# Both cross attentions get their inputs a stage ahead, gates of gated attention formed by ScalarE, turned context ahead of head masks

## Chip, cores and metric

The kernel runs on one core of one Trainium2 chip, as one launch. The metric is the device time of that launch in microseconds (us). Before the change three runs gave 2463.61, 2465.62 and 2470.04 us, so the median is 2465.62 us.

## What is computed

A decoder of two layers works on 32 x 128 = 4096 tokens of width 256, with 16 heads of 16. Each layer has a self attention, a cross attention on a context of the same shape and an expert network, and each of them ends in a residual and a layer norm.

```python
# layer 0: gated linear attention, all 128 tokens of a batch as a scan
gate = sigmoid(x @ Wg.T + bg)
S = g_t * S + k_t v_t ;  y_t = q_t S            # q, k = elu(.) + 1
x = layernorm(x + y @ Wo.T)
# cross attention, in both layers
q, k, v = x @ Wq + bq, ctx @ Wk + bk, ctx @ Wv + bv
x = layernorm(x + softmax(q k / sqrt(16)) v @ Wo + bo)
# experts (top 4 of 8); layer 1: window attention over 128 keys, cross attention, experts (1 of 8)
```

## The kernel before

**Stages.** The launch is a row of stages: `gated_attention` (ga), `cross_attention` (L0x), router and experts of layer 0, a norm, `window_attention` (wa), `cross_attention` again (L1x), router and experts of layer 1. Each stage opens its own semaphores, tiles and a block with one instruction stream for each engine (`open_stage`, line 91). When it closes, all engines meet at a barrier and its semaphores are cleared, so nothing of a stage runs beside the stage ahead of it.

**Tiling.** A stage walks over 16 pairs p of 128-token tiles. Within each engine's stream the order of the work is written out by hand in a function `step(p, ...)`, and engines meet only through semaphores: `after(engine, sem, count)` (line 39) is a wait, `.then_inc` the signal. An engine takes its own instructions strictly in that order, so a wait holds up everything behind it on that engine. The steps of different engines for the same p overlap and work on neighbouring pairs.

**Split numbers.** Every product of float32 numbers is three float16 products (`product`, line 251). So each operand is split: ScalarE (ACT) writes the high part with a copy, then GpSimd (POOL) or VectorE (DVE) writes the low part with a subtraction. For weights this is `Weights` (line 292): `load` (SyncE's queue, SP), `high` (ACT, line 306), `low` (POOL, line 310).

**Gated attention.** Each pair has four halves (two tiles times eight heads). For each, TensorE (PE) spreads the gates over the partitions (`spread_gates`, line 712), DVE turns them into a decay matrix with a scan (line 633) and multiplies the scores with it (line 639), ACT and POOL split the result (lines 526, 451), and PE multiplies it with the values. The gates of pair p+1 are made in step p: ACT writes tanh (line 521), and DVE's `gates` (lines 619 to 625) makes 0.5 tanh + 0.5 in a PSUM tile, sets the first token's gate to zero, casts it to float16 and forms the remainder `gate_parts`. After `half(p, 1)` DVE runs `gates(p + 1)`, then `tail_xT_low(p - 2)` (line 232), then `half(p, 2)`.

**Cross attention.** For each quarter of a pair PE makes first scores in a tile A (line 1123), DVE reduces them to a negated maximum (line 1018), PE subtracts it within the scores S (line 1138), and ACT takes the exponential twice, in float32 and float16 (lines 963, 964). A has one buffer for its two halves: the second half waits until DVE has reduced the first. ACT also masks the float16 queries for four heads (`split_q`, line 947), casts the turned context (`ctxT_hi`, line 969) and applies the layer norm (line 185). DVE follows `ctxT_hi` with `ctxT_lo` (line 1051), and right behind it stands the maximum that PE's second half of A needs. At the head of the stage SP loads the biases, four weights and the first two context pairs, ACT and POOL split them, and PE waits for each split before it projects.

Of the kernel before, what the change touches and what calls it, by code (L numbers as in the profile page):

```python
# [12 lines left out]
P = 128  # L13
# [278 lines left out]
class Weights:  # L292


    def __init__(self, sem, sb, shapes):
        self.raw = [sb(f"w{n}_raw", shape) for n, shape in enumerate(shapes)]
# [44 lines left out]
def gated_attention(nc, mem, spare_rows, x, xT0, wq, wk, wv, wo, wg, bg, diagonals_in, head_rows_in):  # L341


    with ExitStack() as ctx:
        sem, sb, ps = open_stage(nc, ctx, "ga")
        WQ, WK, WV, WG, WO = range(5)
        w = Weights(sem, sb, [[P, DB, D]] * 3 + [[P, DB, GROWS], [P, DB, D]])
        b_g, half_bg = sb("bg", [GROWS, 1]), sb("half_bg", [GROWS, 1])
# [12 lines left out]
        gtanh = sb("gtanh", [GROWS, 2, P])  # L361
# [16 lines left out]
        gate = MK[0:GROWS, 1, :].rearrange("g (j t) -> g j t", j=2)  # L378
# [22 lines left out]
        def _(sp):  # L401
# [22 lines left out]
            w.load(sp, WO, wo)  # L424
            over_pairs_deep(sp, step)
# [6 lines left out]
        def _(pool):  # L432
# [21 lines left out]
            def step(p, k, u, before, more):  # L454
                att_lo(p, 0)
                if more:
                    q_lo(p + 1, 1 - u)
                att_lo(p, 1)
                if more:
                    split_q(p + 1, 1 - u)  # L460
                att_lo(p, 2)
                if more:
                    k_lo(p + 1, 1 - u)
                if more >= 2:
                    x_lo(p + 2, u)
                att_lo(p, 3)
                if before:
                    tail_shift(pool, mem, tl, p - 1)
# [16 lines left out]
        def _(act):  # L485
# [93 lines left out]
            tanh_g(0)  # L579
            v_hi(0, 0)  # L580
# [14 lines left out]
        def _(dve):  # L595
# [55 lines left out]
            def step(p, k, u, before, more):  # L651
# [4 lines left out]
                half(p, 1)  # L656
                if more:
                    gates(p + 1, 1 - u)
                if before >= 2:
                    tail_xT_low(dve, mem, tl, p - 2, MT[:])  # L660
# [8 lines left out]

            dve.memset(zero_rows[:], 0.0).then_inc(zero_ready, 1)  # L670
# [13 lines left out]
        def _(pe):  # L684
# [6 lines left out]
            def proj_k(p, u):  # L691
                after(pe, g_ready, p)
# [108 lines left out]
def cross_attention(nc, mem, tag, ctxT_in, wq, wk, wv, wo, bq, bk, bv, bo):  # L801
# [4 lines left out]
    with ExitStack() as ctx:  # L806
        sem, sb, ps = open_stage(nc, ctx, tag)
        WQ, WK, WV, WO = range(4)
        w = Weights(sem, sb, [[P, DB, D]] * 4)
        b_q, b_k = sb("bq", [P, DB]), sb("bk", [P, DB])  # L810
        b_v, b_o = sb("bv", [P, D]), sb("bo", [P, D])
        ct = [sb(f"ct{u}", [P, DB, PT]) for u in range(2)]
        cc = [parts(sb, f"cc{u}", [P, DB, PT]) for u in range(2)]
# [20 lines left out]
        bias_loaded = sem("bias_loaded")  # L834
        ct_loaded = [sem(f"ct_loaded{u}") for u in range(2)]
        ct_high, ct_low, ones_ready, xb_ready = (sem(n) for n in ("ct_high", "ct_low", "ones_ready", "xb_ready"))
# [11 lines left out]
        def _(sp):  # L848
            def load(p, k, u):
                after(sp, ct_low, p - 1)  # L850
                sp.dma_start(ct[u][:], ctxT_in[:, :, pair_tokens(p)]).then_inc(ct_loaded[u], 16)
# [7 lines left out]
            for dst, src in ((b_q, bq), (b_k, bk), (b_v, bv.to_broadcast([P, D])), (b_o, bo.to_broadcast([P, D]))):  # L859
                sp.dma_start(dst[:], src).then_inc(bias_loaded, 16)  # L860
            w.load(sp, WQ, wq)
            w.load(sp, WK, wk)
            load(0, 0, 0)
            w.load(sp, WV, wv)
            w.load(sp, WO, wo)
            load(1, 0, 1)
# [12 lines left out]
        def _(pool):  # L879
# [17 lines left out]
            def step(p, k, u, before, more):  # L897
# [3 lines left out]
                if more:  # L901
                    ct_lo(p + 1, 1 - u)
# [13 lines left out]
            w.low(pool, WQ)  # L916
            w.low(pool, WK)
            ct_lo(0, 0)
            w.low(pool, WV)
            pool.wait_ge(q_low, 2)  # L920
            split_q(0, 0)
            w.low(pool, WO)
            pool.wait_ge(bias_loaded, 16 * 4)
# [6 lines left out]
        def _(act):  # L930
# [40 lines left out]
            def step(p, k, u, before, more):  # L971
# [12 lines left out]
                exp(p, 1)  # L984
                if more:
                    split_q(p + 1, 1 - u, (0, 1))
                if before:
                    ctxT_hi(p - 1)
# [26 lines left out]
        def _(dve):  # L1015
# [71 lines left out]
            dve.wait_ge(bias_loaded, 16 * 4)  # L1087
# [15 lines left out]
        def _(pe):  # L1103
# [1031 lines left out]
def window_attention(nc, mem, w_qkv, w_out, b_out):  # L2135


    with ExitStack() as ctx:
        sem, sb, ps = open_stage(nc, ctx, "wa")
        WQ, WK, WO = range(3)  # L2140
        w = Weights(sem, sb, [[P, DB, D]] * 3)
        b_o = sb("bo", [P, D])
# [27 lines left out]
        def _(sp):  # L2170
# [3 lines left out]
            w.load(sp, WO, w_out)  # L2174

# [9 lines left out]
        def _(pool):  # L2185
# [19 lines left out]
        def _(act):  # L2205
# [12 lines left out]
            def step(p, k, u, before, more):  # L2218
# [3 lines left out]
                if more:  # L2222
                    softmax(p + 1)
                if more >= 2:
# [226 lines left out]
def decoder(nc, a, out):  # L2451
    with ExitStack() as ctx:
# [32 lines left out]
        def context_layer(tag):  # L2485
            weights = (by_block(a[f"{tag}_xattn_{n}"]) for n in ("Wq", "Wk", "Wv", "Wo"))
            cross_attention(nc, mem, f"{tag}x", ctxT, *weights, a[f"{tag}_xattn_bq"],
                            a[f"{tag}_xattn_bk"], row(a[f"{tag}_xattn_bv"]), row(a[f"{tag}_xattn_bo"]))
# [15 lines left out]
        def first_layer():  # L2504
            gated_attention(nc, mem, spare_rows, a["x"].rearrange("b p d -> p b d"), by_block(a["xT"]),
                            *(by_block(a[f"L0_attn_{n}"]) for n in ("Wq", "Wk", "Wv", "Wo", "Wg")),
                            a["L0_attn_bg"],
                            a["diagonals"].rearrange("p (h t) -> p h t", h=HH),
                            a["head_rows"].rearrange("p (h t) -> p h t", h=H))
            context_layer("L0")  # L2510

        def second_layer():
            norm_of_rows(nc, mem, "n0", x_kept, None)
            window_attention(nc, mem, by_block(a["L1_attn_w_qkv"]), by_block(a["L1_attn_w_out"]),
                             row(a["L1_attn_b_out"]))
            context_layer("L1")
# [45 lines left out]
```

## Time and profile before

| | |
|---|---|
| profiled execution, its own time | 2464.77 us |
| span from first to last instruction | 2463.0 us |
| median of three runs | 2465.62 us |
| PE busy | 1970.0 us (80%) |
| DVE busy | 1512.1 us (61%) |
| ACT busy | 1316.7 us (53%) |
| POOL busy | 1264.4 us (51%) |

The shares are means over stages with different limits. A row of the timeline gives start, duration, engine, line, operation and tiles; in brackets stands how long the engine had been idle and whose signal ended that. "x2" means that two instructions are merged in the row. Consecutive instructions of one engine overlap a little, so a start can lie before the end of the one ahead.

### The profile page before, as it was taken

The numbers are of one execution on the slowest core, as the hardware profiler recorded it, in microseconds if no ns is written. First come the engines' busy times: TensorE is split into PE (matmuls) and PEld (weight loads), VectorE is DVE, ScalarE is ACT, GpSimd is POOL, SyncE is SP. The second block draws the span as 40 slices with busy tenths as digits, with TensorE's granted clock in tenths as the row PEclk, the third lists the DMA queues.
The fourth block names the chain that finished last, engine by engine and source line by source line (L and its number), as shares of the span: only waits on it lengthen the run. The fifth ranks groups of instructions, "written<-read, shape, count | busy, mean of one in ns | idle before, by whom it ended". The sixth has DMA issues, their size and how long they took to land. (4 is left out here: it accounts for less than half of the span.)

```text
span 2463.0 us, 61114 instructions
## 1 busy us (share of the span) xinstructions
PE 1970.0 (80%) x21420; PEld 1596.1 (65%) x21421; DVE 1512.1 (61%) x2852; ACT 1316.7 (53%) x2225; POOL 1264.4 (51%) x1236
## 2 busy tenths in 40 slices
PE   5877776899855799999999999947959899701696
PEld 3555544667632579999999998936846676501585
DVE  5999984777739543434434434356847777576665
ACT  4666645788733544444444444425647878520354
POOL 4777754666610345545545545432236666450585
PEclk8999977999968899999999999968979999855798
DMA  2111101010044423223223233230010000170221
GB/s 75 40 39 38 38 22 48 28 34 26 22 146 162 144 42 51 48 48 52 46 49 52 46 50 50 44 79 29 34 56 27 27 26 30 45 245 4 58 79 37
DMA packets 111920, 136.30 MB, mean 55 GB/s; under 512 B 11644, under 2 KB 100351, under 8 KB 111808
## 3 DMA queue, kind: packets, MB, share of 16 engines
q0 software_dynamic: 31680, 48.25, 10.7%
q1 hardware_dynamic: 71328, 77.33, 9.6%
q10 hardware_dynamic: 8800, 9.18, 1.1%
q8 instruction: 75, 1.23, 0.2%
q14 instruction: 37, 0.30, 0.0%
HBM read 77.56 MB, written 42.21 MB: 49 GB/s over the span
## 5 line engine op out<-in xcount | busy, mean ns | idle before, releaser
L1818 POOL DMA_INDIRECT x_kept<-L_y,L_token x142 | 252.9, 1781 | 366.5 <-DVE L_gate L1940 209.2
L255 PE MATMUL L_HB<-L_xT_hi,L_up_hi 128*128 128x256 f16 x1320 | 362.5, 275 | 6.2 <-DVE L_xT_lo L1928 6.0
L255 PE MATMUL L_YB<-L_down_hi,L_hT_hi 128*128 x1320 | 359.9, 273 | 6.3 <-DVE L_r L1959 5.1
L256 PE MATMUL L_HB<-L_xT_lo,L_up_hi 128*128 128x256 f16 x1320 | 362.4, 275 | 0.0
L257 PE MATMUL L_HB<-L_xT_hi,L_up_lo 128*128 128x256 f16 x1320 | 362.2, 274 | 0.0
L257 PE MATMUL L_YB<-L_down_hi,L_hT_lo 128*128 x1320 | 359.8, 273 | 0.0
L256 PE MATMUL L_YB<-L_down_lo,L_hT_hi 128*128 x1320 | 359.8, 273 | 0.0
L1934 DVE TENSOR_TENSOR L_hT_lo<-L_h,L_hT_hi 128x512 f16<-128x512 f32 x330 | 226.4, 691 | 205.4 <-ACT L_hT_hi L1895 205.4
L1788 POOL DMA_INDIRECT L_rows<-gated_rows,L_token x188 | 189.5, 1008 | 251.5 <-POOLq L100 111.2
L1885 ACT ACTIVATE L_xT_hi<-L_XB 128x512 f16<-128x512 f32 x94 | 55.8, 594 | 414.0 <-PE L_XB L1837 413.9
L1894 ACT ACTIVATE L_h<-L_HB 128x512 f32<-128x512 f32 x330 | 197.0, 597 | 117.0 <-PE L_HB L257 102.9
L1979 DVE TENSOR_SCALAR L_y<-L_YB,L_gate 128x256 f32<-128x256 f32 x142 | 62.2, 480 | 248.7 <-PE L_YB L257 243.0
L1895 ACT ACTIVATE L_hT_hi<-L_HB 128x512 f16<-128x512 f32 x330 | 195.5, 592 | 0.0
L451 POOL TENSOR_TENSOR ga_attc_lo<-ga_att,ga_attc_hi 128x1024 f16<-128x1024 f32 x64 | 136.4, 2131 | 80.0 <-ACT ga_attc_hi L526 80.0
L633 DVE TENSOR_TENSOR_SCAN ga_decay<-ga_GB,ga_diagonals 128x1024 f32<-128x1024 f32 x64 | 146.1, 2282 | 3.4 <-PE ga_GB L712 1.7
L255 PEld LDWEIGHTS L_YB<-L_down_hi,L_hT_hi 128*128 128x128 f16 x1320 | 129.1, 98 | 24.2 <-issue 9.4
L255 PEld LDWEIGHTS L_HB<-L_xT_hi,L_up_hi 128*128 x1320 | 130.1, 99 | 21.8 <-issue 6.9
L257 PEld LDWEIGHTS L_HB<-L_xT_hi,L_up_lo 128*128 x1320 | 130.1, 99 | 15.9
L256 PEld LDWEIGHTS L_HB<-L_xT_lo,L_up_hi 128*128 x1320 | 130.1, 99 | 15.8
L256 PEld LDWEIGHTS L_YB<-L_down_lo,L_hT_hi 128*128 128x128 f16 x1320 | 129.1, 98 | 14.9
L257 PEld LDWEIGHTS L_YB<-L_down_hi,L_hT_lo 128*128 128x128 f16 x1320 | 129.2, 98 | 14.8
L875 POOL TENSOR_TENSOR L1x_probc_lo<-L1x_prob,L1x_probc_hi 128x1024 f16<-128x1024 f32 x32 | 68.2, 2133 | 93.2 <-ACT L1x_probc_hi L964 93.2
(467 smaller groups left out, 6078.5 us busy)
## 6 DMA issues: line engine op xcount, KB each, us to landing
gated_rows<-L_x ACTq DMA_DIRECT2D x2, 4224.0 KB, 18.4
x_kept<-L_x SPq DMA_DIRECT2D x2, 4096.0 KB
r_raw<-in_L_ffn_W SPq DMA_DIRECT2D x16, 512.0 KB
r_raw<-in_L_ffn_up_w SPq DMA_DIRECT2D x10, 512.0 KB
r_raw<-in_L_ffn_down_w SPq DMA_DIRECT2D x10, 512.0 KB
ga_xt<-in_xT SPq DMA_DIRECT2D x16, 256.0 KB, 2.8
ga_xb<-in_x SPq DMA_DIRECT2D x16, 256.0 KB, 2.7
L_x<-ga_xn SPq DMA_DIRECT2D x16, 256.0 KB, 2.5
```

Of the source, the lines that this page charges most:

```text
L255: pe.matmul(out, s_hi, m_hi, start=start, stop=False)
L256: pe.matmul(out, s_hi, m_lo, start=False, stop=False)
L257: return pe.matmul(out, s_lo, m_hi, start=False, stop=stop)
L451: pool.tensor_tensor(att_cut[n % 2].lo[:], att[n % 2][:], att_cut[n % 2].hi[:], ALU.subtract)\
L633: dve.tensor_tensor_scan(decay[n % 2][:].rearrange("p h t -> p (h t)"), GB[:].rearrange("p h t -> p (h t)"), diagonals[:].rearrange("p h t ...
L875: eng.tensor_tensor(prob_cut[n % 2].lo[:], prob[n % 2][:], prob_cut[n % 2].hi[:], ALU.subtract)\
L1788: pool.indirect_dma_start(rows[u][:, t, :], None, gated_rows, token(s, t)).then_inc(rows_loaded[u], 16)
L1818: pool.indirect_dma_start(x_rows, token(s, t), y[s % RING][:, t, :], None, compute_op=ALU.add).then_inc(added, 16)
L1894: act.activation(h32[g % 2][:], bank[:], gelu)
L1895: act.activation(hT[u % 2].hi[:, 2 * g:2 * g + 2, :], bank[:], gelu).then_inc(h_high, 1)
L1934: dve.tensor_tensor(hT[u % 2].lo[:, 2 * g:2 * g + 2, :], h32[g % 2][:], high, ALU.subtract)\
L1979: done = dve.tensor_scalar(y[u][:, t, :], YB[:, t, 0:D], gate[u][:, t, :], None, ALU.mult)
```

## The change

Three things are done.

1. A new class `ContextInputs` holds weights, biases and the first two context pairs of a cross attention. It is opened around the stage ahead (ga for L0x, wa for L1x). That stage's SP loads them once its own weights are split, into the raw tiles of these weights, and its ACT and POOL split them in the last steps, where work for a following pair is missing. Loads, splits and their waits go from the head of `cross_attention`. Its first masks of the queries stand behind the first cast of the keys. The new class has semaphores of its own, so each layer has one more clearing and barrier.
2. In gated attention ACT forms the gate and its float16 copy (`gate_halves`) in an SBUF tile, whose first token is set to zero once; DVE keeps only the remainder. `gate_halves(p + 1)` stands behind `att_hi(p, 1)` on ACT, and DVE's `gates(p + 1)` behind `tail_xT_low(p - 2)`.
3. In cross attention ACT's `ctxT_hi(p - 1)` stands ahead of the first two head masks `split_q(p + 1, ..., (0, 1))`.

```diff
+class ContextInputs:
...
+    def load(self, sp, owner):
+        sp.wait_ge(owner.lo_done, len(owner.cut))
+        for n in range(4):
+            self.w.load(sp, n, self.sources[n])
+        for u in range(2):
+            sp.dma_start(self.ct[u][:], self.ctxT_in[:, :, pair_tokens(u)]).then_inc(self.ct_loaded[u], 16)
+        for dst, src in self.biases:
+            sp.dma_start(dst[:], src).then_inc(self.bias_loaded, 16)
+    def high(self, act, numbers):
+        for n in numbers:
+            if n < 4:
+                self.w.high(act, n)
+            else:
+                act.wait_ge(self.ct_loaded[n - 4], 16)
+                act.activation(self.cc[n - 4].hi[:], self.ct[n - 4][:], ACT.Copy).then_inc(self.ct_high, 1)
+                act.wait_ge(self.bias_loaded, 16 * len(self.biases))
+    def low(self, pool, numbers):
+        for n in numbers:
+            if n < 4:
+                self.w.low(pool, n)
+            else:
+                pool.wait_ge(self.ct_high, n - 3)
+                pool.tensor_tensor(self.cc[n - 4].lo[:], self.ct[n - 4][:], self.cc[n - 4].hi[:], ALU.subtract)\
+                    .then_inc(self.ct_low, 1)
...
@@ gated_attention, SP, then POOL's step @@
             w.load(sp, WO, wo)
+            upcoming.load(sp, w)
...
                 if more:
                     q_lo(p + 1, 1 - u)
+                else:
+                    upcoming.low(pool, (0, 1))
                 att_lo(p, 1)
                 if more:
                     split_q(p + 1, 1 - u)
+                else:
+                    upcoming.low(pool, (2, 3))
                 att_lo(p, 2)
                 if more:
                     k_lo(p + 1, 1 - u)
+                else:
+                    upcoming.low(pool, (4, 5))
@@ gated_attention, ACT @@
+            def gate_halves(p):
+                after(act, gtanh_done, p + 1)
+                after(act, g_ready, p)
+                act.activation(gate[:, :, 1:P], gtanh[:, :, 1:P], ACT.Copy, bias=0.5, scale=0.5)\
+                    .then_inc(gate_done, 1)
+                after(act, gate_done, p + 1)
+                act.activation(gate_hi[:], gate[:], ACT.Copy).then_inc(gate_cast, 1)
...
                 if more:
                     exp_q(p + 1)
                     exp_k(p + 1)
+                else:
+                    upcoming.high(act, (0, 1))
...
                 att_hi(p, 1)
                 if more:
+                    gate_halves(p + 1)
+                if more:
                     k_hi(p + 1, 1 - u)
                     split_q(p + 1, 1 - u, (0, 1))
+                else:
+                    upcoming.high(act, (2, 3, 4, 5))
@@ gated_attention, DVE @@
             def gates(p, u):
-                after(dve, gtanh_done, p + 1)
-                dve.tensor_scalar(gate, gtanh[:], 0.5, 0.5, ALU.mult, ALU.add).then_inc(gate_done, 1)
-                after(dve, gate_done, p + 1)
-                dve.memset(gate[:, :, 0:1], 0.0).then_inc(gate0_done, 1)
-                after(dve, gate0_done, p + 1)
-                dve.tensor_copy(gate_hi[:], gate[:]).then_inc(gate_cast, 1)
                 after(dve, gate_cast, p + 1)
...
                 half(p, 1)
-                if more:
-                    gates(p + 1, 1 - u)
                 if before >= 2:
                     tail_xT_low(dve, mem, tl, p - 2, MT[:])
+                if more:
+                    gates(p + 1, 1 - u)
                 half(p, 2)
@@ cross_attention, ACT @@
                 exp(p, 1)
-                if more:
-                    split_q(p + 1, 1 - u, (0, 1))
                 if before:
                     ctxT_hi(p - 1)
+                if more:
+                    split_q(p + 1, 1 - u, (0, 1))
                 exp(p, 2)
...
-            w.high(act, WQ)
-            w.high(act, WK)
-            ct_hi(0, 0, 0)
-            act.wait_ge(bias_loaded, 16 * 4)
             q_hi(0)
+            k_hi(0, 0)
             split_q(0, 0, range(HG))
-            w.high(act, WV)
-            k_hi(0, 0)
-            w.high(act, WO)
-            ct_hi(1, 0, 1)
@@ cross_attention, PE @@
             pe.wait_ge(ones_ready, 4)
-            pe.wait_ge(w.lo_done, WQ + 1)
             proj_q(0)
-            pe.wait_ge(w.lo_done, WK + 1)
             proj_k(0, 0)
-            pe.wait_ge(w.lo_done, WV + 1)
             proj_v(0, 0)
-            pe.wait_ge(w.lo_done, WO + 1)
@@ window_attention, SP, POOL's step, ACT's step @@
             w.load(sp, WO, w_out)
+            upcoming.load(sp, w)
...
                     add_bias(p + 1, 1 - u)
+                else:
+                    upcoming.low(pool, range(6))
...
                     softmax(p + 1)
+                else:
+                    upcoming.high(act, (2, 3, 4, 5))
+                if more == 1:
+                    upcoming.high(act, (0, 1))
```

## Rows read from the trace of the kernel before

**Rows 1.** Busy us by stretch: PE, PEld, DVE, ACT, POOL; then PEclk, DMA, GB/s

```profile
30.00:340.00 310.00, 246.93 (x3163) 172.69 (x3162) 294.23 (x323) 206.15 (x336) 233.28 (x219) 0.96 0.10 34
385.00:675.00 290.00, 257.49 (x3688) 196.09 (x3685) 211.74 (x394) 225.69 (x340) 189.24 (x200) 0.98 0.08 26
```

**Rows 2.** Waits of DVE in L0x, then L1x: total us, times, longest

```profile
DVE L0x_ctxT_lo L1051 <- ACT L0x_ctxT_hi L969: 28.3, 14, 2.1
...
DVE L1x_ctxT_lo L1051 <- ACT L1x_ctxT_hi L969: 29.5, 15, 2.1
```

**Rows 3.** Timeline of ACT, L0x: start us, us, engine, line, operation, tiles [idle before]

```profile
533.27 1.34 ACT L947 ACTIVATE L0x_q_heads_hi<-L0x_q_hi,const 128x512 f16<-128x512 f16 x2
534.50 0.60 ACT L969 ACTIVATE L0x_ctxT_hi<-L0x_MT 128x512 f16<-128x512 f32 x1
...
539.38 1.02 ACT L963 ACTIVATE L0x_prob<-L0x_S 128x1024 f32<-128x1024 f32 x1 [0.71 <-PE L0x_S L1138]
```

**Rows 4.** Timeline of DVE, then PE, in the same pair

```profile
535.13 0.69 DVE L1051 TENSOR_TENSOR L0x_ctxT_lo<-L0x_MT,L0x_ctxT_hi 128x512 f16<-128x512 f32 x1 [2.06 <-ACT L0x_ctxT_hi L969]
535.74 0.68 DVE L1018 TENSOR_REDUCE L0x_neg_max<-L0x_A 128x4 f16<-128x512 f32 x1
...
536.48 0.39 PE L1123 MATMUL L0x_A<-L0x_kT_hi,L0x_q_heads_hi 64*128 64x128 f16 x4 [1.04 <-DVE L0x_neg_max L1018]
```

**Rows 5.** Timeline of POOL, PE, ACT, DVE at the head of L0x

```profile
376.02 0.46 POOL L915 MEMSET L0x_v_lo<- 128x32 f16 x1
...
384.47 0.37 PE L255 MATMUL L0x_MP<-L_xT_hi,L0x_w_hi 128*128 128x256 f16 x1 [11.22 <-POOL L0x_w_lo L310]
...
388.45 2.56 ACT L947 ACTIVATE L0x_q_heads_hi<-L0x_q_hi,const 128x512 f16<-128x512 f16 x4
...
392.27 0.88 DVE L1031 SCALAR_TENSOR_TENSOR L0x_kT_lo<-L0x_MP,L0x_bk,L0x_kT_hi 128x256 f16<-128x256 f32 x2 [2.87 <-ACT L0x_kT_hi L953]
...
396.61 0.39 PE L1123 MATMUL L0x_A<-L0x_kT_hi,L0x_q_heads_hi 64*128 64x128 f16 x2 [1.75 <-POOL L0x_w_lo L310]
```

**Rows 6.** Timeline of DVE, POOL, PE from wa to L1x

```profile
1822.73 0.69 DVE L232 TENSOR_TENSOR L_xT_lo<-wa_XB,L_xT_hi 128x512 f16<-128x512 f32 x1 [4.49 <-ACT L_xT_hi L227]
...
1824.63 0.46 POOL L915 MEMSET L1x_v_lo<- 128x32 f16 x1
...
1832.81 0.37 PE L255 MATMUL L1x_MP<-L_xT_hi,L1x_w_hi 128*128 128x256 f16 x1 [10.74 <-POOL L1x_w_lo L310]
```

**Rows 7.** Timeline of DVE in one pair of gated attention

```profile
304.48 1.23 DVE L639 TENSOR_TENSOR ga_att<-ga_S,ga_decay 128x1024 f32<-128x1024 f32 x1
305.62 0.41 DVE L619 TENSOR_SCALAR ga_MK<-ga_gtanh 64x256 f32<-64x256 f32 x1
...
306.65 0.47 DVE L625 SCALAR_TENSOR_TENSOR ga_gate_parts<-ga_gate_hi,const,ga_MK 64x256 f16<-64x256 f16 x1
307.28 0.69 DVE L232 TENSOR_TENSOR L_xT_lo<-ga_MT,L_xT_hi 128x512 f32 x1 [0.15 <-DVE ga_gate_parts L625]
307.88 2.28 DVE L633 TENSOR_TENSOR_SCAN ga_decay<-ga_GB,ga_diagonals 128x1024 f32<-128x1024 f32 x1
```

**Rows 8.** Timeline of ACT in the same pair of gated attention

```profile
302.05 0.37 ACT L530 ACTIVATE ga_ctxn<-ga_O 128x256 f32<-128x256 f32 x1
...
303.81 0.46 ACT L521 ACTIVATE ga_gtanh<-ga_MK,ga_half_bg 64x256 f32<-64x256 f32 x1
...
305.74 1.06 ACT L526 ACTIVATE ga_attc_hi<-ga_att 128x1024 f16<-128x1024 f32 x1 [0.39 <-DVE ga_att L639]
306.70 0.61 ACT L513 ACTIVATE ga_kT_hi<-ga_kfeat 128x512 f16<-128x512 f32 x1
```

**Rows 9.** Timeline of POOL: last pair of ga, head of L0x, end of wa

```profile
346.58 2.13 POOL L451 TENSOR_TENSOR ga_attc_lo<-ga_att,ga_attc_hi 128x1024 f16<-128x1024 f32 x1 [1.87 <-ACT ga_attc_hi L526]
...
383.17 2.27 POOL L310 TENSOR_TENSOR L0x_w_lo<-L0x_w_raw,L0x_w_hi 128x512 f16<-128x512 f32 x2 [6.68 <-ACT L0x_w_hi L306]
...
1818.32 0.19 POOL L174 TENSOR_TENSOR wa_minus_mean<-const,wa_moments 128x2 f32<-128x2 f32 x1 [6.93 <-DVE wa_moments L159]
```

More of the change, by code:

```diff
@@ L292, with __init__ @@
 class Weights:
-    def __init__(self, sem, sb, shapes):
-        self.raw = [sb(f"w{n}_raw", shape) for n, shape in enumerate(shapes)]
+    def __init__(self, sem, sb, shapes, raw=True):
+        self.raw = [sb(f"w{n}_raw", shape) for n, shape in enumerate(shapes)] if raw else []
         self.cut = [parts(sb, f"w{n}", shape) for n, shape in enumerate(shapes)]
@@ L347, in gated_attention @@
         w = Weights(sem, sb, [[P, DB, D]] * 3 + [[P, DB, GROWS], [P, DB, D]])
+        upcoming.w.raw = [w.raw[n] for n in (WQ, WK, WV, WO)]
         b_g, half_bg = sb("bg", [GROWS, 1]), sb("half_bg", [GROWS, 1])
@@ L360, in gated_attention @@
         v_cut = [parts(sb, f"v{u}", [P, 2, D]) for u in range(2)]
-        gtanh = sb("gtanh", [GROWS, 2, P])
+        gtanh, gate = sb("gtanh", [GROWS, 2, P]), sb("gate", [GROWS, 2, P])
         gate_hi = sb("gate_hi", [GROWS, 2, P], F16)
@@ L579, in _ @@
             tanh_g(0)
+            act.wait_ge(gate0_done, 1)
+            gate_halves(0)
             v_hi(0, 0)
@@ L656, in step @@
                 half(p, 1)
+                if before >= 2:
+                    tail_xT_low(dve, mem, tl, p - 2, MT[:])
                 if more:
                     gates(p + 1, 1 - u)
-                if before >= 2:
-                    tail_xT_low(dve, mem, tl, p - 2, MT[:])
                 half(p, 2)
@@ L668, in step @@
                     residual(p - 1, k + u - 1, 1 - u)
+            dve.memset(gate[:], 0.0).then_inc(gate0_done, 1)
             dve.memset(zero_rows[:], 0.0).then_inc(zero_ready, 1)
@@ L691, in proj_k @@
             def proj_k(p, u):
-                after(pe, g_ready, p)
+                after(pe, gtanh_done, p)
                 project_T(pe, MK, w.cut[WK], blocks_of(xc[u])).then_inc(k_done, 1)
@@ L808, in cross_attention @@
         WQ, WK, WV, WO = range(4)
[L809 to L813, printed above, removed]
+        w, ct, cc = given.w, given.ct, given.cc
+        b_q, b_k, b_v, b_o = given.b_q, given.b_k, given.b_v, given.b_o
+        ct_loaded, ct_high, ct_low = given.ct_loaded, given.ct_high, given.ct_low
         xb = [sb(f"xb{u}", [P, 2, D]) for u in range(2)]
@@ L832, in cross_attention @@
         MT = ps("MT", [P, 2, PT])
-        bias_loaded = sem("bias_loaded")
-        ct_loaded = [sem(f"ct_loaded{u}") for u in range(2)]
-        ct_high, ct_low, ones_ready, xb_ready = (sem(n) for n in ("ct_high", "ct_low", "ones_ready", "xb_ready"))
+        ones_ready, xb_ready = sem("ones_ready"), sem("xb_ready")
         q_done, k_done, v_done = (sem(n) for n in ("q_done", "k_done", "v_done"))
@@ L857, in step @@
                     tail_send_x(sp, mem, tl, p - 2)
[L859 to L866, printed above, removed]
             over_pairs_late(sp, step)
@@ L900, in step @@
                 v_lo(p, u)
-                if more:
+                if more and not (isinstance(p, int) and p == 0):
                     ct_lo(p + 1, 1 - u)
@@ L984, in step @@
                 exp(p, 1)
+                if before:
+                    ctxT_hi(p - 1)
                 if more:
                     split_q(p + 1, 1 - u, (0, 1))
-                if before:
-                    ctxT_hi(p - 1)
                 exp(p, 2)
@@ L2504, in first_layer @@
         def first_layer():
[L2505 to L2510, printed above, removed]
+            with ExitStack() as ahead:
+                given = context_inputs(ahead, "L0")
+                gated_attention(nc, mem, spare_rows, a["x"].rearrange("b p d -> p b d"), by_block(a["xT"]),
+                                *(by_block(a[f"L0_attn_{n}"]) for n in ("Wq", "Wk", "Wv", "Wo", "Wg")),
+                                a["L0_attn_bg"],
+                                a["diagonals"].rearrange("p (h t) -> p h t", h=HH),
+                                a["head_rows"].rearrange("p (h t) -> p h t", h=H), given)
+                cross_attention(nc, mem, "L0x", given)
         def second_layer():
             norm_of_rows(nc, mem, "n0", x_kept, None)
-            window_attention(nc, mem, by_block(a["L1_attn_w_qkv"]), by_block(a["L1_attn_w_out"]),
-                             row(a["L1_attn_b_out"]))
-            context_layer("L1")
+            with ExitStack() as ahead:
+                given = context_inputs(ahead, "L1")
+                window_attention(nc, mem, by_block(a["L1_attn_w_qkv"]), by_block(a["L1_attn_w_out"]),
+                                 row(a["L1_attn_b_out"]), given)
+                cross_attention(nc, mem, "L1x", given)
         expert_layer(0, by_block(a["L0_ffn_router_w"]), top_experts, a["L0_ffn_up_w"], a["L0_ffn_down_w"], 4 * D,
```

36 lines of the change are left out of this document (21 added, 15 removed).

## The prediction

> **What bounds the kernel now.** I first read the busy time of each engine by stretch, then the waits of the busiest engine, then the timeline of one pair, and the timeline across the ends of stages. In gated attention DVE is busy 294 of 310 us, and its pair runs from operation to operation with gaps of a tenth of a microsecond [rows 1, 7]. So there DVE is the bound, and whatever is added to or taken from its stream shows in full. In cross attention PE is busy 257 of 290 us, DVE only 212 [rows 1]. PE's one long gap in a pair is 1.04 us, in front of the second half of A, and DVE's maximum ends it; that maximum stands right behind `ctxT_lo`, for which DVE had itself been waiting 2.06 us on ACT [rows 4]. The list of waits shows that this is no single case: 28.3 us in 14 waits in L0x, 29.5 us in 15 in L1x, so 2 us in nearly every pair [rows 2]. At the head of each cross attention PE stands still for about 11 us until the first split weight is there [rows 5, 6]. The change aims at all three places, and leaves the experts alone.
>
> **Turned context ahead of the masks.** ACT ran two masks (1.34 us) at 533.27 and `ctxT_hi` at 534.50 [rows 3]. Swapped, `ctxT_hi` begins 1.23 us sooner, so `ctxT_lo` and the maximum can, too. PE's gap of 1.04 us is shorter than that; at most it goes whole, and some 0.1 us of issue stays, so PE could gain 0.9. What is late next is ACT: it runs the same work in the same total, and ahead of its last exponential of the pair it has only 0.71 us of idle time [rows 3], about 0.82 with the 0.11 by which its instructions overlap (533.27 + 1.34 less 534.50). Once PE comes more than that sooner, ACT sets the pace: its chain starts from the exponential of the pair before, through POOL and the layer norm, and nothing in it gets shorter. I take 0.8 us a pair, with 0.7 and 0.9 as ends. The first two masks move back by about 0.5 us and the last two not at all, as ACT's total is the same; PE reads all four only in the next pair. The pairs that gain are those with the long wait: 28.3 us are thirteen waits of 2.06 and one of 1.5, and for the last pair there is no mask to pass [rows 2, 4]. 2 stages x 13 x 0.8 = 20.8 us less (18.2 to 23.4).
>
> **Heads of the cross attentions.** L0x: PE can now start when POOL's last memset ends, at 376.48, instead of 384.47: 8.0 us. The steps behind keep their lengths, but PE's 1.75 us in front of the first scores, a wait for the split of the fourth weight, goes as well [rows 5]. The four masks now stand behind the first cast of the keys, which is over where `kT_lo` starts, 392.27; 2.56 us of masks end at 394.83, and PE reached its wait at 394.86 [rows 5]: just in time, so 9.7 us less, with 7.5 as the weak end, where those masks or the clock of the first projections keep PE. L1x: 1832.81 less 1825.09 is 7.7 us [rows 6]; PE's second wait is not shown there, so 7.7, with 7.0 and 9.7 as ends. Sum 17.4 us.
>
> **What pays for that.** The ten loads go out at the start of the stages ahead, behind their own weights; SP's first loads of later pairs queue behind them, but ACT and DVE want these only a whole step later. ACT's copies take the place of work for a following pair. In the last pair of ga, POOL's idle time ahead of an `att_lo` is 1.87 us, and two low splits are 2.27 [rows 9]; they come three times and push the last `att_lo` back by some 0.7 us (0 to 1.2), which the end of ga follows. In wa all six, 3 x 2.27 = 6.8 us, lie in 6.93 us of idle time [rows 9]: nothing, 0.3 at worst. Each layer gets one more clearing and barrier. From the last work of wa (1823.42) to the end of L1x's first memsets is 1.7 us, with block, clearing, barrier and memsets in it [rows 6]; one more clearing and barrier alone is at most 1.2 (1.67 less the last memset's 0.46) and at least nothing, I take half: two are 1.2 us more.
>
> **Gates.** DVE loses three operations, 305.62 to 306.65: 1.03 us a pair [rows 7]. If nothing waited, 15 pairs would bring 15 us. But the two ACT operations that replace them stand behind `att_hi(p, 1)`, which waits for the very product (`att`) that DVE has just finished. Call the end of that product A (305.71). `att_hi` starts at A + 0.03, and the next instruction of ACT at A + 0.99 [rows 8]. An ACT operation on 64x254 is not in this trace; the nearest are 0.37 us (copy, 128x256) and 0.46 us (tanh with a bias, 64x256) [rows 8]; both new ones are plain, so I take 0.40, near the copy. The second waits for the first; with 0.04 us for each signal the cast ends at A + 1.83, and DVE starts the remainder at A + 1.87. By then `tail_xT_low` is long over (A + 0.5), so DVE stands idle for over a microsecond. With the remainder's 0.47 us and the 0.15 until its own signal is back [rows 7] the scan begins at A + 2.49, against A + 2.17 now [rows 7]. So the pair becomes **longer** by 0.3 us, as a wait on ACT takes the place of the work removed. The ends are 0.1 and 0.65: 0.37 or 0.46 us an operation, and signals of 0.03 or 0.1. The two first pairs have no `tail_xT_low` to cover part of it; their scan now begins at about A + 1.56, so they lose 0.9 each (0.75 to 1.25). 13 x 0.3 + 2 x 0.9 = 5.7 us more (2.8 to 11). On ACT the two operations push `kT_hi` and what is behind by 0.8 us; POOL and PE need those only halves later.
>
> A rule stands against this move. The rows have 0.41 us for the gate operation on DVE and 0.37 to 0.46 for its like on ACT [rows 7, 8]: about equal. The Trainium skill, "ScalarE: Activation LUTs", section "Rules for kernel authors", wants additions and multiplications on VectorE, as up to about three times faster per element in bf16. By that rule the two operations would take some 0.8 us each longer, and the sum would be 25 us smaller. What slow ACT operations would do here is rival (3), priced from rows.
>
> **Sum.** -20.8 - 17.4 + 0.7 + 1.2 + 5.7 = -30.6 us. The profiled execution took 2464.8 us (span 2463.0), 0.9 under the median of the runs. 2464.8 - 30.6 = 2434.2: I say 2434 us. All the best ends together give 40 us less, the worst 18: the forecast's own range is 2425 to 2447.
>
> **Rivals.** (1) The swap on ACT brings little, as another wait takes over at once: POOL's chain to the layer norm, or the cast of the keys, ends PE's next wait. For it speaks that ACT has just 0.71 us in hand; against it that this 0.71 us is idle time [rows 3]. With 0.2 us a pair: 15.6 less gain, 2450 us. (2) The gates come free: DVE does not wait, and saves 1.03 us a pair. It would need the cast to be done at A + 0.5, 1.3 us before the order on ACT allows; 15.4 gained and 5.7 not lost: 2413 us. (3) ACT's two operations are slow, as slow as its operation on 128x1024, 1.06 us [rows 8]: 2 x 0.66 x 15 = 20 us more, 2454 us. The two rows of like size speak against it. (4) The heads shrink by half only, since a load or split in the stage ahead holds up that stage: 2443 us. (5) Slower than before: TensorE's clock. The granted clock is 0.96 and 0.98 in the two stages [rows 1], near its upper level of 2.4 GHz; at 1.2 GHz each matmul takes about twice as long. L0x's stretch holds 257 us of PE work for its 16 pairs [rows 1], 16 us each, so each pair at the lower level costs up to 16 us, and from two of the 32 pairs on nothing is left of the gain. For it: PE idles a little longer in each gated pair. Against: in cross attention, where PE is the bound, its gaps get shorter. At three pairs: 2480 us.
>
> **How the numbers follow.** The forecast 0.71; (1) 0.11; (2) 0.05; (3) 0.03; (4) 0.04; (5) 0.03; two of (1), (3) and (4) together, 2459 to 2470, 0.03. A measurement of this kernel tells 0.3%, 7.4 us, from no change. Faster by more: the forecast and (1) to (4) alone, 0.94, less 0.01 for (3) with the worst ends: 0.93. Within: 0.04. Slower: 0.03. The range from 2424 to 2452 takes in the forecast's own, (4) and most of (1): about 0.83.
>
> **What would show it.** Right: in the gated stage DVE's remainder has an idle time of 1.2 to 1.5 us ended by ACT's cast, and a pair is 0.3 us longer; in cross attention PE's gap in front of A shrinks to 0.1 or 0.2 us, the pair is 0.8 us shorter, and ACT's 0.71 us in front of the exponential is gone; PE's first projection comes right after POOL's memsets; stage ends are half a microsecond longer. Wrong: a gated pair that is shorter than before (the gates come free), a cross pair shorter by under 0.3 us (rival 1), or a head in which PE still waits over 3 us. The sum depends most on the 26 pairs of cross attention: each 0.1 us a pair there is 2.6 us.

## The result, and the profile after the change

The changed kernel takes 2450.31 us (median of four runs, 2448.86 to 2453.64), the kernel before 2467.54 us. The ratio is 0.9933, with a 95% interval of 0.9914 to 0.9953. So it is faster, by 17 us, where the prediction said 31. The time lies within the range from 2424 to 2452 us, at its upper edge, but only because two other steps brought 6 us more than forecast. The profiled run took 2448.86 us, with a span of 2446.8 us.

Where the time went can be read from one instruction that every stage has once a pair, the residual on DVE (line 150). The view by tile gives its durations (least, median and largest ns), its first and its last start, and its shapes. First for the kernel before:

```profile
L150 DVE TENSOR_TENSOR ga_r<-ga_MT,ga_xb x16: 678/680/692, 69.3 to 367.7; 128x512 f32<-128x512 f32 x16
L150 DVE TENSOR_TENSOR L0x_r<-L0x_MT,L0x_xb x16: 679/680/692, 431.3 to 692.0; 128x512 f32<-128x512 f32 x16
L150 DVE TENSOR_TENSOR wa_r<-wa_Y,wa_xb x16: 678/681/693, 1694.4 to 1816.4; 128x512 f32<-128x512 f32 x16
L150 DVE TENSOR_TENSOR L1x_r<-L1x_MT,L1x_xb x16: 679/680/692, 1878.1 to 2141.0; 128x512 f32<-128x512 f32 x16
```

and for the changed kernel:

```profile
L150 DVE TENSOR_TENSOR ga_r<-ga_MT,ga_xb x16: 680/692/692, 75.6 to 396.2; 128x512 f32<-128x512 f32 x16
L150 DVE TENSOR_TENSOR L0x_r<-L0x_MT,L0x_xb x16: 680/682/692, 448.9 to 698.3; 128x512 f32<-128x512 f32 x16
L150 DVE TENSOR_TENSOR wa_r<-wa_Y,wa_xb x16: 680/681/692, 1702.7 to 1824.7; 128x512 f32<-128x512 f32 x16
L150 DVE TENSOR_TENSOR L1x_r<-L1x_MT,L1x_xb x16: 680/680/692, 1876.0 to 2126.3; 128x512 f32<-128x512 f32 x16
```

The differences of these starts cut the span into stretches:

| stretch | before | after | difference |
|---|---|---|---|
| start to the last residual of ga | 367.7 | 396.2 | +28.5 |
| from there to the first residual of L0x (head) | 63.6 | 52.7 | -10.9 |
| loop of L0x | 260.7 | 249.4 | -11.3 |
| experts of layer 0, norm, first pair of wa | 1002.4 | 1004.4 | +2.0 |
| loop of wa | 122.0 | 122.0 | 0 |
| last residual of wa to the first of L1x (head) | 61.7 | 51.3 | -10.4 |
| loop of L1x | 262.9 | 250.3 | -12.6 |
| rest, to the end of the span | 322.0 | 320.5 | -1.5 |

Both cross attentions gained what was forecast and a little more, 45 us in all. Gated attention gave 28.5 us of it back, where 6.4 had been expected (5.7 for the gates, 0.7 for the subtractions at its end). About 2 us of such a difference can be chance: in experiment 6 below, whose gated attention is that of the kernel before, the first and the last residual of ga start 2.3 us later than there. One pair of that stage shows how, in the timelines of DVE, POOL and ACT of the changed kernel:

```profile
330.43 0.69 DVE L232 TENSOR_TENSOR L_xT_lo<-ga_MT,L_xT_hi 128x512 f32 x1
332.24 1.70 DVE L689 SCALAR_TENSOR_TENSOR ga_gate_parts<-ga_gate_hi,const,ga_gate 64x256 f16<-64x256 f16 x1 [1.12 <-ACT ga_gate_hi L584]
334.06 2.29 DVE L697 TENSOR_TENSOR_SCAN ga_decay<-ga_GB,ga_diagonals 128x1024 f32<-128x1024 f32 x1
...
331.53 2.12 POOL L499 TENSOR_TENSOR ga_attc_lo<-ga_att,ga_attc_hi 128x1024 f16<-128x1024 f32 x1 [1.14 <-ACT ga_attc_hi L588]
...
330.40 1.06 ACT L588 ACTIVATE ga_attc_hi<-ga_att 128x1024 f16<-128x1024 f32 x1
331.36 0.40 ACT L581 ACTIVATE ga_gate<-ga_gtanh 64x254 f32<-64x254 f32 x1
331.79 0.42 ACT L584 ACTIVATE ga_gate_hi<-ga_gate 64x256 f16<-64x256 f32 x1
```

ACT does what the prediction said: 0.40 and 0.42 us an operation, and DVE stands idle for 1.12 us. But the remainder, the one gate operation left on DVE, takes 1.70 us, where it took 0.47 before [rows 7]. It ends at 333.94, 0.29 us after POOL's subtraction `att_lo` has ended (331.53 + 2.12 = 333.65). Of its two full-sized inputs one used to be in PSUM (`ga_MK` in [rows 7]); now both are in SBUF.

The other steps, in the lists of waits (total us, times, longest; two lines on PE of the kernel before, then the changed kernel), then in the changed kernel's timelines of ACT, DVE and PE in one cross pair, and of PE and POOL at the two heads:

```profile
PE L0x_A L1123 <- DVE L0x_neg_max L1018: 20.2, 33, 1.1
...
PE L1x_A L1123 <- DVE L1x_neg_max L1018: 20.5, 34, 1.1
```

```profile
PE L0x_A L1162 <- DVE L0x_neg_max L1058: 7.9, 26, 0.8
...
PE L1x_A L1162 <- DVE L1x_neg_max L1058: 7.6, 25, 0.9
...
DVE ga_gate_parts L689 <- ACT ga_gate_hi L584: 26.1, 16, 6.6
...
DVE L0x_ctxT_lo L1091 <- ACT L0x_ctxT_hi L1016: 14.9, 16, 1.8
DVE L1x_ctxT_lo L1091 <- ACT L1x_ctxT_hi L1016: 14.9, 16, 1.8
```

```profile
563.80 0.61 ACT L1016 ACTIVATE L0x_ctxT_hi<-L0x_MT 128x512 f16<-128x512 f32 x1
564.27 1.35 ACT L994 ACTIVATE L0x_q_heads_hi<-L0x_q_hi,const 128x512 f16<-128x512 f16 x2
...
569.06 1.04 ACT L1010 ACTIVATE L0x_prob<-L0x_S 128x1024 f32<-128x1024 f32 x1
...
564.44 0.69 DVE L1091 TENSOR_TENSOR L0x_ctxT_lo<-L0x_MT,L0x_ctxT_hi 128x512 f16<-128x512 f32 x1 [0.84 <-ACT L0x_ctxT_hi L1016]
...
565.43 0.53 PE L327 MATMUL L0x_S<-L0x_q_heads_hi,L0x_kT_lo 64*128 64x512 f16 x2
566.10 0.39 PE L1162 MATMUL L0x_A<-L0x_kT_hi,L0x_q_heads_hi 64*128 64x128 f16 x4
...
405.03 0.40 PE L255 MATMUL L0x_MP<-L_xT_hi,L0x_w_hi 128*128 128x256 f16 x1 [3.26 <-POOL L0x_v_lo L968]
...
1833.38 0.40 PE L255 MATMUL L1x_MP<-L_xT_hi,L1x_w_hi 128*128 128x256 f16 x1 [3.06 <-POOL L1x_v_lo L968]
...
1824.05 2.26 POOL L384 TENSOR_TENSOR L1x_cc_lo<-L1x_ct,L1x_cc_hi 128x512 f16<-128x512 f32 x2
1826.58 0.19 POOL L174 TENSOR_TENSOR wa_minus_mean<-const,wa_moments 128x2 f32<-128x2 f32 x1 [0.27 <-DVE wa_moments L159]
```

DVE's wait for the turned context fell from 2.06 to 0.84 us [rows 4]; over a whole stage it was 31.3 us in 16 waits and is 14.9 ([rows 2] cover stretches that leave out the last waits). PE's gap in front of the second half of A, 1.04 us before [rows 4], is 0.14 (565.43 + 0.53 to 566.10), and its waits for the maximum are 12.3 and 12.9 us shorter, about what the loops are. The idle time of ACT in front of the pair's last exponential (0.71, [rows 3]) is gone. PE's first projection now waits for memsets only, 3.26 and 3.06 us in place of 11.22 and 10.74 [rows 5, 6]. The six subtractions at the end of wa fit: POOL still waits 0.27 us for DVE behind them. At the end of ga the last two pairs, from the fourteenth residual to the last, take 32.0 us in place of 31.5, where 0.7 had been expected.

In the busy times by stretch (columns as in [rows 1]) the cross attention is as before, but in gated attention TensorE's granted clock has fallen from 0.96 to 0.83:

```profile
30.00:340.00 310.00, 258.41 (x2914) 172.78 (x2912) 277.00 (x252) 198.44 (x340) 213.57 (x200) 0.83 0.13 40
414.00:704.00 290.00, 265.25 (x3816) 202.36 (x3816) 222.65 (x412) 229.56 (x345) 190.06 (x202) 0.98 0.08 25
```

### The profile page after: what moved, and what is told of

Read it like the earlier page. It is cut to its first block and busy times, and to the rows that moved or that the text cites. A ratio compares the mean times of both kernels' runs of the same rounds, so it can differ in the third digit from the quotient of the medians.

```text
span 2446.8 us, 61140 instructions
## 1 busy us (share of the span) xinstructions
PE 2002.2 (82%) x21420; PEld 1610.6 (66%) x21421; DVE 1520.9 (62%) x2805; ACT 1321.8 (54%) x2257; POOL 1266.1 (52%) x1236
## 3 DMA queue, kind: packets, MB, share of 16 engines
q0 software_dynamic: 31680, 48.25, 10.9%
q8 instruction: 75, 1.23, 0.2%
## 6 DMA issues: line engine op xcount, KB each, us to landing
gated_rows<-L_x ACTq DMA_DIRECT2D x2, 4224.0 KB, 18.5
```

## Experiments

The first four ask why the remainder takes 1.70 us and what that costs; the last three size the parts of the change.

**1. The gate tile back in PSUM.** Only the gate tile changes its place, with what this needs: ACT still makes it, the zero of the first token comes from the tanh tile (set to -1 there once), and PE's key projection waits for the remainder again, as the gate lies in its tile MK.

```diff
-        gtanh, gate = sb("gtanh", [GROWS, 2, P]), sb("gate", [GROWS, 2, P])
+        gtanh = sb("gtanh", [GROWS, 2, P])
...
+        gate = MK[0:GROWS, 1, :].rearrange("g (j t) -> g j t", j=2)
...
-                act.activation(gate[:, :, 1:P], gtanh[:, :, 1:P], ACT.Copy, bias=0.5, scale=0.5)\
+                act.activation(gate, gtanh[:], ACT.Copy, bias=0.5, scale=0.5)\
...
-                after(pe, gtanh_done, p)
+                after(pe, g_ready, p)
```

> The changed kernel, with the gate tile alone moved back to PSUM: ScalarE still forms it and its float16 copy, in the same places of its order; the zero of the first token comes from a tanh tile whose first token is set to -1 once, so no instruction is added to the loop, and the key projection waits for the remainder as it did before the change. Theory 1 (the remainder on DVE, which now has two inputs in SBUF, waits until POOL's subtraction att_lo, which reads SBUF too, has ended): the remainder falls from 1.70 to about 0.5 us in 15 pairs, the gated pair from about 22.2 to about 21.0 us, and the time by 15 x 1.2 = 18 us to 2432 us (2427 to 2437). Theory 2 (what costs is that DVE waits 1.1 to 1.9 us in each pair for ScalarE's float16 gate; a shorter remainder is only waited for elsewhere): the time stays within 5 us of the changed kernel's 2449 to 2450 us. Theory 3 (two SBUF inputs are slow by themselves, POOL or not): the same 2432 us as theory 1.

Measured: 2423.64 us, ratio 0.9836 (0.9819 to 0.9854). The remainder in the query by tile (least, median and largest ns), a pair of DVE and POOL, and the residual of ga:

```profile
L690 DVE SCALAR_TENSOR_TENSOR ga_gate_parts<-ga_gate_hi,const,ga_MK x16: 471/472/473, 25.5 to 332.5; 64x256 f16<-64x256 f16 x16
...
332.51 0.47 DVE L690 SCALAR_TENSOR_TENSOR ga_gate_parts<-ga_gate_hi,const,ga_MK 64x256 f16<-64x256 f16 x1 [1.21 <-ACT ga_gate_hi L585]
...
331.88 2.13 POOL L500 TENSOR_TENSOR ga_attc_lo<-ga_att,ga_attc_hi 128x1024 f16<-128x1024 f32 x1 [1.41 <-ACT ga_attc_hi L589]
...
L150 DVE TENSOR_TENSOR ga_r<-ga_MT,ga_xb x16: 678/680/692, 71.3 to 373.1; 128x512 f32<-128x512 f32 x16
```

POOL's `att_lo` runs from 331.88 to 334.01, right across the remainder, and the remainder takes 0.47 us all the same. DVE's wait for ACT is as long as ever (1.21 us), so theory 2 falls: the wait was there, but it was not what cost the 23 us. The last residual of ga starts 373.1 us in, 5.4 us later than before the change, against 6.4 forecast. Of the 23.1 us won in this stage 15 x 1.23 = 18.5 are the remainder itself. The other 4.6 lie in small gaps of the loop (2.7 us) and ahead of its first residual (1.9); the last two pairs are equally long, 32.0 us, in both. TensorE's granted clock in the first stretch is 0.90 here against 0.83, but that the clock is their cause was not tried. Per pair, from the second to the fourteenth residual, the kernel before takes 20.53 us, the changed one 22.17, this one 20.73.

**2. Both inputs in SBUF, POOL out of the way.** Theory 3, that two SBUF inputs are slow by themselves, is still open.

```diff
                 att_lo(p, 0)
...
+                if more:
+                    after(pool, g_ready, p + 2)
                 att_lo(p, 1)
```

> The changed kernel, gate in SBUF, with one wait added on POOL: its subtraction att_lo(p, 1) starts only when DVE's remainder for pair p+1 is done, so the two never run at once. Theory 1 (the remainder waits for POOL's instruction): the remainder takes about 0.5 us with both inputs in SBUF as they are; att_lo starts about 1.2 us later than now, and the scan about 1.2 us earlier; time 2432 us if the later att_lo is waited for by nobody, up to 2450 us if TensorE waits for it as long as was won. Theory 2 (ScalarE's order): the remainder takes about 0.5 us too, but the time stays at 2449 us or above. Theory 3 (two SBUF inputs slow by themselves): the remainder stays at 1.7 us, and since att_lo then starts 2.4 us later than now the time is 2450 to 2475 us.

Measured: 2432.94 us, ratio 0.9866 (0.9842 to 0.9890).

```profile
L691 DVE SCALAR_TENSOR_TENSOR ga_gate_parts<-ga_gate_hi,const,ga_gate x16: 475/476/509, 25.7 to 336.0; 64x256 f16<-64x256 f16 x16
...
336.56 2.12 POOL L499 TENSOR_TENSOR ga_attc_lo<-ga_att,ga_attc_hi 128x1024 f16<-128x1024 f32 x1 [2.68 <-DVE ga_gate_parts L691]
```

The same instruction on the same SBUF tiles takes 0.48 us when POOL waits for it. Theory 3 falls. What made it slow is the POOL instruction beside it. The time is at the lower end of what was expected, so the later `att_lo` is little waited for.

**3. POOL's subtraction in two halves.** Does DVE share with POOL, or wait until its instruction ends?

```diff
             def att_lo(p, n):
                 after(pool, att_high, 4 * p + n + 1)
+                if n == 1:
+                    cut, half = att_cut[1], HH // 2
+                    pool.tensor_tensor(cut.lo[:, 0:half], att[1][:, 0:half], cut.hi[:, 0:half], ALU.subtract)
+                    pool.tensor_tensor(cut.lo[:, half:], att[1][:, half:], cut.hi[:, half:], ALU.subtract)\
+                        .then_inc(att_low, 1)
+                    return
```

> The changed kernel, with POOL's subtraction att_lo(p, 1) made in two instructions of half the width (some 1.1 us each in place of one of 2.12 us), started at the same time. It asks what the remainder waits for. If DVE's instruction waits until the POOL instruction under way has ended, it gets its turn at the boundary of the two halves: the remainder takes 0.5 to 1.0 us in place of 1.70, the second half of att_lo may be later by some 0.3 us, and the time falls by 15 x 0.7 to 1.2 = 10 to 18 us, to 2432 to 2440 us. If the two share the SBUF in turns, element by element, and the remainder is slow as long as POOL works, it keeps about 1.7 us and the time stays at 2449 us (within 5). If two SBUF inputs are slow by themselves: 1.7 us and 2449 us as well.

Measured: 2434.33 us, ratio 0.9878 (0.9860 to 0.9896).

```profile
L695 DVE SCALAR_TENSOR_TENSOR ga_gate_parts<-ga_gate_hi,const,ga_gate x16: 508/726/729, 26.0 to 337.5; 64x256 f16<-64x256 f16 x16
...
337.52 0.73 DVE L695 SCALAR_TENSOR_TENSOR ga_gate_parts<-ga_gate_hi,const,ga_gate 64x256 f16<-64x256 f16 x1 [1.28 <-ACT ga_gate_hi L590]
...
336.81 1.16 POOL L501 TENSOR_TENSOR ga_attc_lo<-ga_att,ga_attc_hi 128x512 f16<-128x512 f32 x1 [1.41 <-ACT ga_attc_hi L594]
337.93 1.34 POOL L502 TENSOR_TENSOR ga_attc_lo<-ga_att,ga_attc_hi 128x512 f16<-128x512 f32 x1
...
358.23 1.15 POOL L502 TENSOR_TENSOR ga_attc_lo<-ga_att,ga_attc_hi 128x512 f16<-128x512 f32 x1
```

The first half ends at 337.97, the remainder at 338.25, 0.28 us later; in the changed kernel it came 0.29 us after the whole. And now the second half is the one that pays: 1.34 us against 1.16; in the last pair, which has no remainder, it takes 1.15. POOL works without a break through both halves, so taking turns would have kept the remainder slow. So DVE's instruction waits until the POOL instruction under way has ended, and then POOL's next one waits in turn. The Trainium skill, "SBUF — State Buffer", section "SBUF: two separate sides", states this: DVE and GpSimd share one pair of SBUF ports, for which a DVE instruction with two SBUF inputs contends with a GpSimd instruction that reads SBUF, and whichever starts first holds it for the whole instruction. Experiments 1 to 3 agree: 0.47 us with one SBUF input, 0.48 with two and POOL held back, 0.73 and 1.70 as POOL's instruction is short or long.

**4. The gate ahead of `att_hi` on ACT.** The gate's two operations are then done before POOL gets its work, and before DVE asks for them.

```diff
+                if more:
+                    gate_halves(p + 1)
                 att_hi(p, 1)
                 if more:
-                    gate_halves(p + 1)
-                if more:
                     k_hi(p + 1, 1 - u)
```

> The changed kernel, gate in SBUF, with ScalarE's two gate instructions put ahead of att_hi(p, 1) in place of behind it. ScalarE's copy att_hi, and with it POOL's att_lo, starts some 0.8 us later, and the float16 gate is there about 1.0 us earlier, some 0.3 us after DVE's xT_lo has ended. Theory 1 (the remainder waits for att_lo): the remainder now ends before att_lo starts and takes about 0.5 us, and the DVE wait of 1.1 to 1.3 us ahead of it shrinks to 0.3 us or less: 15 x (1.2 + 0.9) = 31 us less, 2418 us, if nobody waits for the later att_lo, and up to 2436 us if 0.8 us of it come back in each pair. Theory 2 (ScalarE's order alone costs): the remainder stays at 1.7 us where it is, and only the wait goes: 2434 us. Theory 3 (two SBUF inputs slow by themselves): the remainder stays at 1.7 us, 2434 us.

Measured: 2420.12 us, ratio 0.9812 (0.9797 to 0.9828). This version beats both kernels, the changed one by 30 us.

```profile
325.26 0.68 DVE L232 TENSOR_TENSOR L_xT_lo<-ga_MT,L_xT_hi 128x512 f16<-128x512 f32 x1
325.94 0.48 DVE L689 SCALAR_TENSOR_TENSOR ga_gate_parts<-ga_gate_hi,const,ga_gate 64x256 f16<-64x256 f16 x1
...
326.93 2.12 POOL L499 TENSOR_TENSOR ga_attc_lo<-ga_att,ga_attc_hi 128x1024 f16<-128x1024 f32 x1 [1.56 <-ACT ga_attc_hi L588]
...
318.71 0.60 ACT L547 ACTIVATE ga_qexp<-ga_MQ 128x512 f32<-128x512 f32 x1 [3.27 <-PE ga_MQ L257]
...
L150 DVE TENSOR_TENSOR ga_r<-ga_MT,ga_xb x16: 678/680/692, 71.1 to 366.6; 128x512 f32<-128x512 f32 x16
```

The remainder ends at 326.42, before `att_lo` starts, and no idle time stands in front of it. Against experiment 1 the wait of 1.2 us is gone in 15 pairs, 18 us, but the stage got only 373.1 - 366.6 = 6.5 us shorter. What is late next is the projection of the queries: ACT stands idle for 3.27 us in front of its first exponential, for PE, and over the 13 pairs between the first and the fourteenth residual DVE waits 7.5 us for what ACT makes of the projections of queries and keys, against 0.8 in experiment 1. Why PE comes no sooner was not tried. As times, 2423.64 and 2420.12 us, the two versions are hardly told apart: the intervals of their ratios touch.

**5. to 7. The parts by themselves.** Experiment 5 is the changed kernel with the gates on DVE as before; 6 is the kernel before with the exchange on ACT alone; 7 is the kernel before with the inputs ahead alone, which is experiment 5 with the lines of 6 in their old order.

```diff
@@ experiment 5, DVE (ACT's gate_halves goes, too) @@
+                after(dve, gtanh_done, p + 1)
+                dve.tensor_scalar(gate, gtanh[:], 0.5, 0.5, ALU.mult, ALU.add).then_inc(gate_done, 1)
+                after(dve, gate_done, p + 1)
+                dve.memset(gate[:, :, 0:1], 0.0).then_inc(gate0_done, 1)
+                after(dve, gate0_done, p + 1)
+                dve.tensor_copy(gate_hi[:], gate[:]).then_inc(gate_cast, 1)
                 after(dve, gate_cast, p + 1)
...
                 half(p, 1)
+                if more:
+                    gates(p + 1, 1 - u)
                 if before >= 2:
                     tail_xT_low(dve, mem, tl, p - 2, MT[:])
-                if more:
-                    gates(p + 1, 1 - u)
@@ experiment 6, ACT @@
-                if more:
-                    split_q(p + 1, 1 - u, (0, 1))
                 if before:
                     ctxT_hi(p - 1)
+                if more:
+                    split_q(p + 1, 1 - u, (0, 1))
```

> The changed kernel with its gates undone: DVE forms gate, zero, float16 copy and remainder as before, in PSUM and in the old place; inputs ahead and the exchange on ScalarE stay. It sizes these two together. By the terms of the prediction (exchange -20.8, heads -17.4, subtractions +0.7, clears +1.2: -36.3) 2428 us. By the stretches of the changed kernel's trace, in which the two cross attentions are 21.8 and 22.5 us shorter and the rest about 2 us longer: -42, so 2422 us. If the stages after gated attention had gained only because of the gates (its last pair, its clock), the time is 2440 us or more.

> The kernel before with one thing changed: in both cross attentions ScalarE makes the turned context's float16 copy ahead of the two head masks. The prediction's term: 26 pairs x 0.8 us = -20.8, so 2444 us. If the gain per pair is the 0.85 us read from the changed kernel's trace (17.96 to about 17.1 us) in all 15 pairs of both stages: -25.5, so 2439 us. If it is worth little by itself, because DVE then waits for the reduction behind it: 2460 us or more.

> The kernel before with the inputs of both cross attentions loaded and split in the stage ahead, gates and order on ScalarE as before. The prediction's terms: heads -17.4, subtractions at the end of gated attention +0.7, clears and barriers +1.2: -15.5, so 2449 us. If the loads and splits beside the last pairs cost more than was priced, or the next head starts late for another reason: 2455 us or more. If gains of both parts add up, this run's gain and that of the exchange alone sum to that of the kernel with the gates as before, within 4 us.

| kernel | us | ratio (95% interval) |
|---|---|---|
| 5, gates as before | 2425.63 | 0.9838 (0.9825 to 0.9852) |
| 6, exchange alone | 2441.97 | 0.9902 (0.9887 to 0.9917) |
| 7, inputs ahead alone | 2448.12 | 0.9917 (0.9903 to 0.9932) |

The kernel before took 2466.35 us beside them. So the exchange is worth 24.4 us, the inputs ahead 18.2, and both together 40.7: they add up within 2 us. The rest of the change, the gates, costs 2450.31 - 2425.63 = 24.7 us, by medians that come from two sets of runs; by the ratios, 0.9933 less 0.9838, it is 23.4. With the gate in PSUM (experiment 1) moving the gates costs nothing that these runs can tell: 0.9836 against 0.9838. The residuals of experiment 6, then of 7:

```profile
L150 DVE TENSOR_TENSOR L0x_r<-L0x_MT,L0x_xb x16: 679/680/692, 433.6 to 683.3; 128x512 f32<-128x512 f32 x16
L150 DVE TENSOR_TENSOR L1x_r<-L1x_MT,L1x_xb x16: 679/680/692, 1870.1 to 2120.2; 128x512 f32<-128x512 f32 x16
```

```profile
L150 DVE TENSOR_TENSOR ga_r<-ga_MT,ga_xb x16: 679/680/692, 72.4 to 371.2; 128x512 f32<-128x512 f32 x16
L150 DVE TENSOR_TENSOR L0x_r<-L0x_MT,L0x_xb x16: 679/681/692, 425.4 to 686.7; 128x512 f32<-128x512 f32 x16
L150 DVE TENSOR_TENSOR wa_r<-wa_Y,wa_xb x16: 679/681/692, 1690.8 to 1812.8; 128x512 f32<-128x512 f32 x16
L150 DVE TENSOR_TENSOR L1x_r<-L1x_MT,L1x_xb x16: 680/681/692, 1864.1 to 2126.8; 128x512 f32<-128x512 f32 x16
```

The exchange alone makes the loops 249.7 and 250.1 us long, 11.0 and 12.8 less than before. The inputs ahead leave the loops alone (261.3 and 262.7) and make the heads 54.2 and 51.3 us long, 9.4 and 10.4 less. The two parts act in different places, and each where it was said to.

## Why the prediction was right or wrong

**Where it failed: the step on the gates.** The prediction let the remainder keep its old price: "With the remainder's 0.47 us and the 0.15 until its own signal is back". It followed who waits for whom, and that came true: an idle time of 1.11 to 1.28 us in front of the remainder, 1.88 in the first two pairs (26.1 us less the prologue's 6.6 in all), against 1.2 to 1.5 foretold. But a tile was moved as well as the work on it, and the price of the reading instruction was taken from rows in which one input was in PSUM. In SBUF, beside `att_lo`, it is 1.70 us. With that one number 15 x 1.23 = 18.5 us are missing from the sum. Experiment 1 gives the step its old price back, and then a pair is 0.2 us longer than before, where the prediction had 0.3, against 1.64 in the changed kernel. The end of the stage is 5.4 us later, where the sum had 5.7 for the gates and 0.7 for the subtractions; by the time of the launch not even that can be told (0.9836 against 0.9838), so the 5.7 are not confirmed to better than a few us.

The step could have been seen to be in doubt. POOL's subtraction takes 2.13 us [rows 9] and starts when `att_hi` ends; the gate's two ACT operations follow `att_hi`, too; so the remainder was bound to fall into POOL's time. What was missing was the question what changes for an instruction when its operand changes place.

**The exchange.** The mechanism was right, the size a little small: 20.8 us forecast, 24.4 by experiment 6. The count was right: between the residuals of a stage the first thirteen steps got shorter, the last two did not (25.3 us before and after). In experiment 6 the thirteen are 10.9 us shorter in L0x, 0.84 a step where the sum had 0.8, and 12.7 in L1x, where one step that took 20.23 us before and takes 17.73 gave 2.5 and the others 0.85 each; why that one was long is open. As forecast ACT is late next; its idle time in front of the exponential is used up.

**The heads.** 17.4 us less 1.2 for clears and 0.7 for the end of ga is 15.5; experiment 7 gave 18.2. PE's first projection comes 7.9 us sooner after the last residual in L0x and 7.7 in L1x, where 8.0 and 7.7 were forecast. The clears do not lie in the heads: `ContextInputs` is closed behind the cross attention, and what they cost there can't be told from the rest (+2.0 us in the table above, +0.1 in experiment 5). The remaining gain of the heads (1.5 us in L0x, 2.7 in L1x) depends on TensorE's clock as well. In L1x, the stretch of the second projection, in the kernel before and in experiment 7 (columns as in [rows 1]):

```profile
1837.60:1842.20 4.60, 2.72 (x12) 1.59 (x12) 0.87 (x2) 3.81 (x8) 2.54 (x4) 0.50 0.00 0
```

```profile
1826.10:1829.40 3.30, 1.47 (x12) 1.10 (x12) 0.86 (x2) 1.73 (x4) 2.70 (x4) 1.00 0.00 0
```

The same twelve matmuls run at 1.2 GHz before and at 2.4 in experiment 7, and the stretch is 1.3 us shorter; over the three projections this makes 2.6 us that the sum did not have (12.10 us before, 9.51 in experiment 7, from the first projection to the first scores). In L0x it went the other way: the second projection ran at a granted clock of 1.00 before and at 0.50 in experiment 7, so the 1.75 us of PE's second wait, which did go, were partly eaten up. That the head of L0x came out near its price (9.4 against 9.7) is in part luck. What sets the clock there was not tried; PE's idle time ahead of the first projection, 11 us before and 3 in experiment 7 in both stages, does not tell the two apart.

**The rivals.** Rival (1) named 2450 us, which is the time measured, but that is luck, as its reason did not occur: it let the exchange bring little, and that brought more than forecast. Rival (2), gates that come free, did not occur in the changed kernel, since its condition, a cast done by the time DVE asks, was not met; experiment 4 meets it, by another order on ACT. Rival (3) looked for slow ACT operations; they take 0.40 and 0.42 us, close to the 0.40 assumed, so the rule of the Trainium skill that was weighed there ("ScalarE: Activation LUTs", "Rules for kernel authors") did not decide. The rival priced the right kind of loss, 20 us in this loop, on the wrong engine. Rival (4) did not occur: both heads shrank in full. Rival (5), the clock, came in part, and where less was said of it: 0.83 in the gated loop, where DVE is the bound, 0.98 in cross attention; at the head of L1x it even gave time back.

Two parts brought more than forecast (3.6 and 2.7 us) and the gates cost some 19 us more, which leaves the gain some 13 us smaller. Without the two the time would have lain near 2457 us, outside the range.

## What to carry to other kernels

When a change moves a tile from PSUM to SBUF, price again every instruction that reads it: a DVE operation that now has two inputs in SBUF may have to wait for a POOL instruction under way that reads SBUF, so look up in POOL's timeline what runs at that moment. Keeping one operand in PSUM, moving the operation out of POOL's time, or cutting POOL's instruction each mended it here, by some 24, 17 to 30 and 14 us (differences of the ratios, times 2465 us). And where work moves to an engine for which the old one then waits, weigh its place in that engine's order: the same two ACT operations one place earlier made 30 us of difference.

## What the runs showed of the hardware that had not been expected

An instruction of 0.47 us took 1.70, and the 1.23 us between stand in no list of waits: the profile counts them as busy, so DVE's busy time, not its idle time, hides such a wait. It ends 0.28 to 0.29 us after POOL's record does, less than the 0.47 us that the whole takes, so a part of it runs ahead of the wait, or POOL's record is a little long; that was not settled.
